# A segment mean on Trainium2: one-hots and second remainder of a pair ahead of the first remainder of the next

### Which function is being tuned?

```python
tgt = edge_index[1]                                   # 100000 edges, sorted by target
agg = jax.ops.segment_sum(edge_features, tgt, num_segments=N_NODES)      # 100000 x 64
counts = jax.ops.segment_sum(jnp.ones((edge_features.shape[0],), ...), tgt, num_segments=N_NODES)
agg = agg / jnp.maximum(counts, 1.0)[:, None]
combined = jnp.concatenate([agg, node_features], axis=1)
h = jax.nn.relu(combined @ W1 + b1)
out = h @ W2 + b2
```

### What was edited?

VectorE's loop over pairs now makes the one-hots and the second remainder of pair k first and the first remainder of pair k+2 behind them. Before, it was the other way. Apart from this, TensorE's first `hidden` matmul names the six loads of weights among its conditions. No instruction's size or number changes.

```diff
             for k in range(0, NQ, 2):
                 s = k % DB
-                if k + 2 < NQ:
-                    rest_one(k + 2)
                 e.wait_ge(p_seg, k - DB + 2)
                 e.done(eng.tensor_tensor(oh[:, 2 * s:2 * s + 4, :, :], bc(iob4[:, :, :], 1, 4),
...
                 e.wait_ge(v_r1, k // 2 + 1)
                 e.done(eng.tensor_tensor(lo[:, s:s + 2, :, 0:64], r1f[:, s:s + 2, :, :], r1b[:, s:s + 2, :, :, 1],
                                          ALU.subtract), v_lo)
+                if k + 2 < NQ:
+                    rest_one(k + 2)
                 if k < 10:
                     chunks_begun(3 + k // 2)
...
                     e.wait_ge(v_hp, 4 * gi + c - 1)
+                    e.wait_ge(ld_w0, 16 * 6)
                     e.wait_ge(a_part, PLAST)
```

### What does the profiler show before the change?

How to read it: one execution, slowest core, us unless ns; L and a number is a source line. 1 busy time by engine, 2 the same in 40 slices (tenths; PEclk the granted TensorE clock), 3 DMA queues, 4 the chain that set the end, 5 groups by cost and what they waited for, 6 DMA issues and landing times.

```text
span 1233.2 us, 29931 instructions
## 1 busy us (share of the span) xinstructions
PE 1103.8 (90%) x11510; PEld 889.1 (72%) x11510; DVE 839.6 (68%) x1675; ACT 454.8 (37%) x1099; POOL 353.3 (29%) x337
## 2 busy tenths in 40 slices
PE   5779999899977999999999999993999999944996
PEld 5777777767757999999999999992445455643665
DVE  8999898966676888788878886665930144664221
ACT  1566533244353444444444444443510001111221
POOL 1013323370002344333433343321352012221441
PEclk9889999999978999999999999996999999976998
DMA  8545666401137686656689787768995455720210
GB/s 239 160 146 153 172 179 165 139 3 36 59 124 189 138 175 154 124 105 136 138 201 211 155 190 148 150 114 225 296 331 161 121 177 162 237 88 26 61 59 18
DMA packets 327571, 180.78 MB, mean 147 GB/s; under 512 B 250932, under 2 KB 283273, under 8 KB 327390
## 3 DMA queue, kind: packets, MB, share of 16 engines
q1 hardware_dynamic: 311758, 139.27, 45.4%
q0 software_dynamic: 14064, 36.91, 9.8%
q10 hardware_dynamic: 1600, 2.62, 0.8%
HBM read 124.58 MB, written 57.06 MB: 147 GB/s over the span
## 4 chain that ended last, share of the span: by engine, by line
PE 77%; DVE 14%; DMA 5%; issue 3%; ACT 1%; POOL 0%; SPq 0%; POOLq 0%; DVEq 0%
PE ps L1843 14%; PE ps L1787 10%; PE ps L1797 10%; PE ps L1808 9%; PE ps L1757 6%; PE ps L1914 4%; PE ps L1902 4%; PE ps L1686 3%; PE ps L1604 3%; DMA arena<-in_edge_attr_dram 2%; DVE arena L1122 2%; DVE arena L1139 2%; DVE arena L1143 2%; PE ps L1616 2%; PE ps L1661 2%
## 5 line engine op out<-in xcount | busy, mean ns | idle before, releaser
L1843 PE MATMUL ps<-arena 128*128 128x512 f16 (+2 forms) x1036 | 200.6, 354 | 23.3 <-DMA arena<-y_scr,yidx 22.1
L946 ACT ACTIVATE arena<-ps 98x512 f16<-98x512 f32 x296 | 162.5, 596 | 153.4 <-PE ps L1757 151.4
L1843 PEld LDWEIGHTS ps<-arena 128*128 128x128 f16 x1036 | 99.1, 98 | 121.5 <-issue 25.6
L747 POOL DMA_INDIRECT y_scr<-arena,tok_out x64 | 98.8, 1544 | 287.2 <-DVE arena L1351 272.5
L1616 PE MATMUL ps<-arena 128*128 128x65 bf16 x976 | 122.2, 205 | 34.1 <-DVE arena L1143 33.9
L1616 PEld LDWEIGHTS ps<-arena 128*128 128x128 bf16 x976 | 110.1, 123 | 50.9 <-DVE arena L1143 42.5
L1307 DVE TENSOR_TENSOR arena<-iob,CB 128x1568 bf16<-128x1568 bf16 x148 | 143.7, 971 | 0.0
L1787 PE MATMUL ps<-arena 128*128 128x128 f32 x1024 | 131.9, 283 | 0.0
L1797 PE MATMUL ps<-arena 128*128 128x128 f32 x1024 | 129.5, 280 | 0.0
L1808 PE MATMUL ps<-arena 128*128 128x256 f32 x512 | 124.0, 385 | 0.1
L1787 PEld LDWEIGHTS ps<-arena 128*128 128x128 f32 x1024 | 121.8, 195 | 0.0
(11 more groups left out here) (311 smaller groups left out, 1885.8 us busy)
## 6 DMA issues: line engine op xcount, KB each, us to landing
arena<-in_edge_attr_dram SPq DMA_DIRECT2D x120, 256.0 KB, 2.6
a_scr<-arena SPq DMA_DIRECT2D x74, 392.0 KB
arena<-in_L_ffn_w_dram SPq DMA_DIRECT2D x54, 512.0 KB, 5.3
arena<-a_scr SPq DMA_DIRECT2D x41, 384.0 KB
arena<-a_scr SPq DMA_DIRECT2D x37, 256.0 KB
arena<-y_scr SPq DMA_DIRECT2D x22, 256.0 KB
arena<-a_scr SPq DMA_DIRECT2D x37, 96.0 KB
X<-in_x_dram SPq DMA_DIRECT2D x4, 768.0 KB
```

The costliest lines, as they stand in the source:

```text
L946: eng.activation(ev[0:AR, m % NEV, 8 * (h % 4):8 * (h % 4) + 8, :], PS[ABANK[h % 3]][0:AR, :].rearrange("p (s b) -> p s b", b=LN), ACT.Ide ...
L1843: ins = eng.matmul(PS[SBANK[u][c]][:, 0:w], yv[0:KR, k, 256 * part + 128 * c:256 * part + 128 * c + 128], ab[0:KR, (o + AB0) % NAB, at:at ...
```

### What were the times without the change?

| what | us |
|---|---|
| median of 3 runs | 1239.56 (1233.57 to 1243.85) |
| the profiled execution | 1235.01 |
| its span, first to last instruction | 1233.2 |
| TensorE busy | 1103.8 (90%) |
| VectorE busy | 839.6 (68%) |
| ScalarE busy | 454.8 (37%) |
| GpSimd busy | 353.3 (29%) |

### Faster or slower?

The kernel now needs 0.78% less time.

Eleven executions of the changed kernel have a median of 1229.16 us, eleven of the kernel before 1238.42: a ratio of 0.9922 with a 95% interval of 0.9905 to 0.9940. One of the eleven after the change took 1249.86 us, in a slower state at a lower granted clock (0.946 in place of 0.951 to 0.956); it is in the median, and the ratio leaves it out. The forecast was 1229.1. The profiled execution took 1224.86 us (span 1223.1) against 1235.01 (1233.2), 10.15 us less.

What follows compares the result with a forecast made beforehand. It took VectorE, then TensorE, then VectorE to bound three stretches of the segment-mean loop; terms of 2.9 + 2.1 + 2.6 + 2.9 = 10.5 us off the median 1239.56 gave 1229.1 us, range 1222 to 1237.

Steps and rivals of the forecast that it cites:

- First stretch: Loop from 20.9 to 105 us, VectorE the bound: all 2.9 us of waits ahead of the first remainder go.
- Third stretch: Loop from 205 to 246 us, VectorE the bound again: all 2.9 us of waits ahead of the first remainder go.
- Second stretch: Loop from 105 to 205 us, TensorE the bound: 2.1 us of TensorE's waits go, plus 2.6 us of VectorE's lead.
- The lead: VectorE leaves the second stretch ahead of TensorE by 2.6 us, between 1.5 and 3.4, and spends it in the third.
- The sum: Whole loop: 2.9 + 2.1 + 2.6 + 2.9 = 10.5 us off, with VectorE's busy time unchanged.
- The second remainder's own input: VectorE's loop: result usable 1.25 us after the first remainder's start, needed at 2.27 us, covered by the one-hots; costs nothing.
- The added wait: TensorE's wait on six weight loads, issued by 155.65 us, at a matmul starting at 254.7 us: costs nothing.
- What follows moves as a whole: Stages behind the loop start from each engine's last group's sum, so they shift earlier by the loop's whole gain.
- Loads become the limit: Rival, loop: VectorE further ahead waits for slots and loses the lead; gain only 5.8 us, 1233.8 us; chance 0.22.
- The wait only moves: Rival, loop: the first remainder still stops VectorE, now holding up pair k+2's one-hots; no gain, 1239.6 us; chance 0.10.
- More comes: Rival, loop: full 3.4 us lead and 6.6 us in the second stretch; gain 15.8 us, 1223.8 us; chance 0.18.
- Slower: Rival, loop: the second remainder waits for its producer two instructions before; at 0.38 us more per pair, 1252 us; chance 0.06.

Runs made afterwards that it cites:

- without its cover: Changed kernel with a pair's one-hots moved behind its second remainder, which then directly follows the first remainder it reads: 1228.07 us, ratio 0.9926 to before.
- a ring of 10: Changed kernel with 10 load slots in place of 8: 1222.37 us, again 1222.86, without the added wait 1223.71; old order with it and the added wait: 1231.35.
- both edits: 10 load slots in place of 8 and room for four pairs in place of three: old order with added wait 1229.24 us (0.9927), changed kernel 1224.05 (0.9892).

### Why was the prediction right, step by step?

**The cause.** It was named as the wait for room and loads at the first remainder, behind which a pair's ready work queues. The order alone has the whole gain, larger buffers in the old order give the same time, and an earlier wait makes it far worse. This is shown.

**First stretch, 2.9 us.** All went: no row for line 1122 is left there.

**Third stretch, 2.9 us.** 2.4 went; one wait of 0.5 us for a load, at the stretch's beginning, stayed.

**Second stretch, 2.1 + 2.6 us.** VectorE's idle time there fell from 9.5 to 4.4 us, 5.1 in place of 4.7. TensorE's own waits went, as forecast. The lead can be read: the second remainder that starts at 188.84 ends at 190.06, and TensorE begins its pair (groups 94 and 95) at 193.21, 3.2 us later; the lead of the next two pairs is 2.8 us. The value was chosen between 1.5 and 3.4, and came out in the upper half. (Of the terms behind it, the 0.25 us from the release to the first remainder are 0.14 in most of the waits for the sum; it changes the lead by 0.1 us.) As forecast it is spent in the third stretch: the matmuls of pair 104 begin 0.05 us behind their second remainder's end, at 207.89.

```profile
193.21 0.19 PE L1616 MATMUL ps<-arena 128*128 128x65 bf16 x1
...
207.89 0.22 PE L1616 MATMUL ps<-arena 128*128 128x65 bf16 x1 [0.45 <-DVE arena L1141]
```

**The sum, 10.5 us.** The idle time that went is 10.5 us; stretch by stretch it was off by 0.4 us up and 0.5 us down. As the loop's gain the sum was too small, because it took VectorE's busy time for fixed: the loop became 12.1 us shorter, and the overlap of 0.08 us that each wait destroys makes 1.3 of the other 1.6 us. The forecasts of 236.5 and 240.7 us for the loop's end were thus 2.6 and 2.8 us late, a third of it by the first load.

**What costs nothing.** The second remainder's own input: no idle time stands ahead of line 1141, and the price without its cover is 0.12 us per pair, the 0.03 that was read and the lost overlap. The added wait: nothing that the runs resolve. The small vectors: within the loop VectorE has no wait but those ahead of line 1122. The gathers: they were priced at nothing, and in the kernel after nothing shows that they cost anything; in its second profile ScalarE's last copy came 2.1 us late beside a long gather (last section), and whether the one makes the other was not tested.

**"What follows moves as a whole".** Not quite: the stage behind took 2.8 us more in this execution, at a lower clock. The profiled total, 10.15 us, is close to the forecast in part by luck, because this and the unforeseen 2.7 us cancel. The times of many executions do not free the sum of that: the changed order with the ring of 8 makes the loop 12.1 to 12.4 us shorter in its three profiles, but the time by 9.7, 10.0 and 11.3 us by the ratios (0.78% of 1238.42 is the first, with 7.4 to 11.8 as its interval). So some 2 us of the loop's gain do not reach the end on average, of the same size as what the sum had left out. That 1229.16 meets 1229.1 to a tenth is luck too: the forecast started from 1239.56, the median of three, and the median of eleven is 1238.42.

**The rivals.** *Loads become the limit*: a ring of 10 takes them away and the loop hardly changes. *The wait only moves*: it did not. *More comes*: the weight loads' waits for VectorE went from the second stretch too (6.6 us before, no row after), but it gave 5.1 us and not the 6.6 + 3.4 of that rival; what did come was the overlap. *Slower*: the result is usable after 1.25 us, as worked out.

### What carries over to other kernels?

Where one engine's list mixes work that is ready with work that waits for a buffer, put the wait as late as the next use allows: here moving it behind one pair's ready work gained what an extra pair in two buffers gains, without the memory. Count the gain only where that engine, or one that it starves, sets the length of the stretch, and price a wait at its idle time plus the overlap it breaks. Then ask whether the order and a larger buffer add up: here a ring of 10 on top of the order gave the fastest kernel, 1222.4 to 1223.7 us in three runs, though the loop explains less than 1 us of the 5 between it and the order alone.

### What was not expected of the hardware?

A single gather of GpSimd took 27.92 us in the kernel after, where its 19 of this form have a median of 1.30 us (GpSimd's timeline):

```profile
96.05 27.92 POOL L708 DMA_INDIRECT arena<-dc_scr,cidx  x1 [3.89 <-PE ps L1623]
```

No wait of the other engines for it stands in the loop there. Gathers of 15 us or more occur in eight of the fourteen profiles: in seven of the eight with the new order (not with the one-hots last) and in the old order with both edits. The longest in the kernel before took 3.03 us. What makes them long was not tested.

ScalarE's last copy of the loop, which releases the means, starts 0.13 us after the last sum in eleven profiles, but 2.3 to 3.0 us after it in the two kernels with both edits and in the changed kernel run again. These are just the three in which a gather of the second 19 took 18.5 to 34.6 us. The changed kernel run again (GpSimd's timeline, then ScalarE's), and the copy in the kernel after:

```profile
215.27 19.65 POOL L708 DMA_INDIRECT arena<-sc_scr,cidx  x1 [4.20 <-PE ps L1623]
238.81 0.23 ACT L856 ACTIVATE wkb<-ps 128x65 f32 x1 [2.89 <-remote]
```

```profile
237.63 0.23 ACT L856 ACTIVATE wkb<-ps 128x65 f32 x1 [0.72 <-PE ps L1623]
```

There the means start 239.07 us into the span, 1.2 us later than in the kernel after although the loop ends 1.0 us sooner. The copy waits for no gather in the program, so the two going together is a coincidence of three or has a cause that these traces do not name.

A clock of 0.90 or 0.96 in one half of one stage, 2.8 us, is as much as a quarter of the effect studied. A comparison of two single profiles is good to about that, and the medians are needed for the rest.
